# Decoder on one core: constants queued behind the rows, identity products behind the first four turns

## The chip, the cores and the metric

The kernel runs on one core of a Trainium2 chip. Its engines are TensorE (PE in the profile, with its weight loads as PEld), VectorE (DVE), ScalarE (ACT), GpSimd (POOL) and SyncE (SP), which here only issues DMAs. Time is the device time of one execution in microseconds, and the median of several runs is compared.

## The reference

Six layers over `x` of 16 batches x 128 tokens x 128 features, with a context of 77 tokens per batch. Cut to what matters here:

```
x = layernorm(x + relu_attention(x))          # 16 heads of 8, weights relu(q k / sqrt 8), normalized by their sum
x = layernorm(x + cross_attention(ctx, x))    # 16 heads of 64, softmax
x = layernorm(x + expert_ffn(x))              # 16 experts, each takes its top 32 tokens
x = layernorm(x + decayed_mix_and_ffn(x))
x = layernorm(x + cross_attention_2(x, ctx))  # 16 heads of 8, softmax
x = layernorm(x + x @ ternary(weight))
```

The change concerns the loads and the start of the first layer only: `qkv = x @ w_qkv`, then the scores `relu(q k / sqrt 8)` and their product with `v`.

## The kernel before

One program does all 16 batches. Four batches are in flight, each in a slot (`SLOTS = 4`) with its own SBUF tiles and its own two banks of PSUM (`ps0` to `ps3`). Each engine runs a generator per batch, and a written-out string of digits per engine (`ORDERS`) says which batch takes its next step. The order on an engine is thus fixed in the program, and only semaphores decide when a step starts. TensorE begins with the steps 0, 1, 3, 2, which are the first turns of these four batches.

SyncE issues the rows of batches 0 to 3 (`inputs`, 132 KB each: the tokens, the context and 8 more columns), then five pieces of the weights (`wts`) in the order of their use, then waits for the last one and issues sixteen small copies. ScalarE issues three loads before its first work: the first columns of the constants (`cst`: the identity matrix `ident` and `pick`), the weight piece `qkv1`, and the rest of the constants (1841 columns, semaphore `const_loaded`). For `const_loaded` wait GpSimd, before all its work on batches (L338), VectorE ahead of each of the first four L643, and TensorE ahead of seven column turns in batch 0 (L915).

The path of a batch at the start is: `turn` of its rows (L845, called at L905), a copy by ScalarE into `xt` (L420), three projections with `qkv1` (L911 to L913), VectorE's L643, which lays the queries apart by head, the scores in two halves by `group_scores` (L860), on each half a ReLU, shared by ScalarE (L420) and VectorE (L647), and then the sums with the values by `narrow_sums` (L870). The two halves of the scores use the same PSUM banks, so the second waits for the ReLU of the first. ScalarE copies the four `xt` in the order 0, 3, 2, 1, and TensorE's first projections are those of batch 1.

Before the first turn TensorE does two products of 512 columns on zeros (L893, `WARM = 2`), whose result nothing uses.

Of the kernel before, what the change touches and what calls it, by code (L numbers as in the profile page):

```python
# [24 lines left out]
B, S, D = 16, 128, 128  # L25
# [9 lines left out]
BANK = 512  # L35
SLOTS = 4
# [20 lines left out]
def offsets(parts):  # L57
    at, out = 0, {}
    for name, n in parts:
        out[name] = (at, at + n)  # L60
        at += n
    return out, at
# [3 lines left out]
CONST_AT, CONST_COLS = offsets(CONST)  # L66
# [68 lines left out]
def decoder(nc, rows_in, weights, const, out):  # L135
# [3 lines left out]
    with held:  # L139
        def sb(name, cols, dt=F, rows=128):  # L140
            return held.enter_context(nc.sbuf_tensor(name, [rows, cols], dt))
# [6 lines left out]
        def sem(name):  # L148
            if name not in sems:
                sems[name] = held.enter_context(nc.semaphore(name))  # L150
            return sems[name]
# [3 lines left out]
        cst = sb("cst", CONST_COLS)  # L155
# [50 lines left out]
        def mark(name, b):  # L206
            who = HOME[name]
            return sem(f"{who}_done{b % SLOTS}"), b // SLOTS * len(MARKS[who]) + MARKS[who].index(name) + 1

        def did(name, b):  # L210
            who = HOME[name]
            counted[who, b] = counted.get((who, b), 0) + 1
            assert MARKS[who][counted[who, b] - 1] == name, (who, name, counted[who, b])
            return sem(f"{who}_done{b % SLOTS}"), 1

        def loads(b, s):

            return b * (16 // SLOTS) + 16 - s * (16 // SLOTS)
# [5 lines left out]
        def row(name, rows=128):  # L224
            at = CONST_AT[name]
            return cst[0:rows, at[0]:at[1]]
# [54 lines left out]
        @block.sync  # L281
        def _(sp):
            def load(b, s):
                sp.dma_start(inputs[s][:, :], rows_in[bass.ds(b, 1), :, :].rearrange("b p n -> (b p) n")).then_inc(sem(f"x_loaded{s}"), 16)

            def store(b, s):
                sp.dma_start(out[bass.ds(b, 1), :, :].rearrange("b p n -> (b p) n"), res[s][:, :]).then_inc(sem(f"stored{s}"), 16)

            load(0, 0)
            for b in range(1, SLOTS):  # L290
                load(b, b)
            at = WEIGHT_AT[PIECES[0]][1]
            for k, name in enumerate(PIECES[1:]):
                end = WEIGHT_AT[name][1]
                sp.dma_start(wts[:, at:end], weights[:, at:end]).then_inc(sem(f"w_loaded{k + 1}"), 16)
                at = end

            at = WEIGHT_AT["out4"][0]
            sp.wait_ge(sem(f"w_loaded{len(PIECES) - 1}"), 16)
            for g in range(G4):  # L300
                for j in range(4):
                    h = 4 * g + j
                    sp.dma_start(wts[HD * h:HD * h + HD, at:at + D], weights[32 * j:32 * j + HD, at + g * D:at + (g + 1) * D]).then_inc(sem("out4_placed"), 16)

            for b in range(B):
                if b + SLOTS < B:
                    sp.wait_ge(*mark("x_used", b))
                    sp.wait_ge(*mark("f_used", b))
                    sp.wait_ge(*mark("c_turned", b))
                    load(b + SLOTS, b % SLOTS)  # L310
                if b >= SLOTS - 1:
                    sp.wait_ge(*mark("out_ready", b - SLOTS + 1))
                    store(b - SLOTS + 1, (b + 1) % SLOTS)
            for b in range(B - SLOTS + 1, B):
                sp.wait_ge(*mark("out_ready", b))
                store(b, b % SLOTS)
            for s in range(SLOTS):
                sp.wait_ge(sem(f"stored{s}"), 16 * (B // SLOTS))
# [85 lines left out]
        def _(act):  # L404
            first = CONST_AT["pick"][1]
            act.dma_start(cst[:, 0:first], const[:, 0:first]).then_inc(sem("ident_loaded"), 16)
            at = slice(*WEIGHT_AT["qkv1"])
            act.dma_start(wts[:, at], weights[:, at]).then_inc(sem("w_loaded0"), 16)
            act.dma_start(cst[:, first:CONST_COLS], const[:, first:CONST_COLS]).then_inc(sem("const_loaded"), 16)
            act.wait_ge(sem("ident_loaded"), 16)  # L410
            act.activation(ident_r[:, :], row("ident"), ACT.Copy).then_inc(sem("ident_ready"), 1)
            act.activation(pick_r[:, :], row("pick"), ACT.Copy).then_inc(sem("ident_ready"), 1)
# [428 lines left out]
        def _(pe):  # L841
            mm = pe.matmul

            def turn(out_, src):
                return pe.transpose(out_, src, row("ident", src.shape[0])[:, 0:src.shape[0]])  # L845
# [4 lines left out]
            def piece(name, b):  # L850

                if b == 0 or (b < SLOTS and name == PIECES[0]):
                    for k in range(PIECES.index(name) + 1):
                        pe.wait_ge(sem(f"w_loaded{k}"), 16)
# [47 lines left out]
            def q0(b, s):  # L902
                p = ps[s]
                pe.wait_ge(sem(f"x_loaded{s}"), loads(b, s))
                turn(p[:, 0:D], xin[s][:, :]).then_inc(*did("x1_turned", b))  # L905
                yield
                piece("qkv1", b)
                if b >= SLOTS:
                    ready("var_z6", b - SLOTS)
                ready("x1t_ready", b)  # L910
                mm(p[:, 0:D], weight("qkv1", 0, D), xt[s][:, :], start=True, stop=True)  # L911
                mm(p[:, BANK + D:BANK + 2 * D], weight("qkv1", D, 2 * D), xt[s][:, :], start=True, stop=True)
                mm(p[:, BANK + 2 * D:BANK + 3 * D], xt[s][:, :], weight("qkv1", 2 * D, 3 * D), start=True, stop=True).then_inc(*did("qkv1_ready", b))  # L913
                if b == 0:
                    pe.wait_ge(sem("const_loaded"), 16)  # L915
                    for k, name in enumerate(TURNED):
                        r = turn(p[:, BANK + k:BANK + k + 1], row(name, 1))
                    r.then_inc(sem("cols_turned"), 1)
                yield
                ready("q1_apart", b)  # L920
                ready("v1_ready", b)
                group_scores(p, s, 0, own_q, kt, S).then_inc(*did("a1_ready0", b))
                yield
                ready("p1_act0", b)
                ready("p1_dve0", b)
                group_scores(p, s, 1, own_q, kt, S).then_inc(*did("a1_ready1", b))
                yield
                piece("out1", b)
                ready("p1_act1", b)
                ready("p1_dve1", b)  # L930
                for g in range(G4):
                    r = narrow_sums(p, s, v9, 128, g)
                    if g < 3:
                        yield
                r.then_inc(*did("o1_summed", b))
                yield
                ready("cn_ready", b)
                turn(p[:, BANK:BANK + C], junk[s][0:C, :])
                turn(p[:, BANK + C:BANK + 2 * C], cin[s][:, :]).then_inc(*did("c_turned", b))
                yield  # L940
                ready("o1_moved", b)
                turn_sums(p, s).then_inc(*did("o1_ready", b))
                yield
                ready("ct_ready", b)
                mm(p[:, BANK:BANK + C], weight("kv5", 0, D), ct[s][:, C:2 * C], start=True, stop=True)
                mm(p[0:C, BANK + D:BANK + 2 * D], ct[s][:, C:2 * C], weight("kv5", D, 2 * D), start=True, stop=True).then_inc(*did("kv5_ready", b))
                yield
                ready("o1_normed", b)
                turn(p[:, 0:D], oo[s][:, :]).then_inc(*did("o1_turned", b))
                yield  # L950
                ready("o1t_ready", b)
                mm(p[:, 0:D], xt[s][:, :], weight("out1"), start=True, stop=True).then_inc(*did("y1_ready", b))
                yield
                for k in (4, 5, 6, 7, 0, 1, 2, 3):
                    if k % 4 == 0:
                        ready("v5_ready" if k else "var_y1", b)
                    at = k // 4 * BANK + k % 4 * C
                    for c in range(0, 128, COLS):
                        r = mm(p[c:c + COLS, at:at + C], weight("k2", k * 128 + c, k * 128 + c + COLS), ct[s][:, 0:C], start=True, stop=True)
                    if k == 7:  # L960
                        yield
                r.then_inc(*did("k2_ready", b))
                yield
                ready("k2t_ready", b)
                for k in range(2):
                    mm(p[0:C, k * BANK:(k + 1) * BANK], ct[s][:, 0:C], weight("v2", k * BANK, (k + 1) * BANK), start=True, stop=True).then_inc(*did(f"v2_ready{k}", b))
                    yield
# [306 lines left out]
```

## Time and profile before

| | us |
|---|---|
| median of 3 runs | 722.18 |
| all three | 720.54, 722.18, 726.77 |
| profiled execution, its own time | 726.24 |
| its span, first to last instruction | 724.4 |
| TensorE busy | 681.0 (94% of the span) |
| VectorE busy | 533.2 (74%) |
| ScalarE busy | 336.4 (46%) |
| GpSimd busy | 181.1 (25%) |
| mean granted TensorE clock | 0.971 of full speed |

A float32 product appears in the records as two MATMUL entries, a turn (transpose) as one. A granted clock of 1.00 is 2.4 GHz and 0.50 is 1.2 GHz, the two levels that it takes here. The chain of work is followed back from the last instruction: each piece is what the next one had to wait for.

### The profile page before, as it was taken

What the parts mean: (1) busy time and instruction counts of PE and PEld (TensorE: products, weight loads), DVE (VectorE), ACT (ScalarE), POOL (GpSimd) and SP (SyncE); (2) the same over time, 40 slices, a digit from 0 to 9 for tenths busy, and PEclk for the clock granted to TensorE, in tenths of its full rate; (3) what the DMA queues carried; (4) which work ended last, traced back from release to release, by engine and by line L of the source; (5) the groups of instructions that cost most, each with busy time, mean ns of one, the idle gap of its engine ahead of it and who ended that gap; (6) DMA issues with size and microseconds to landing.
All of it is one profiled execution on the core that took longest, in us unless ns stands there. A gap on an engine that the chain in (4) does not pass through costs nothing.

```text
span 724.4 us, 25651 instructions
## 1 busy us (share of the span) xinstructions
PE 681.0 (94%) x10942; PEld 522.1 (72%) x10942; DVE 533.2 (74%) x1872; ACT 336.4 (46%) x912; POOL 181.1 (25%) x530
## 2 busy tenths in 40 slices
PE   6999988999899999899999999999999999989996
PEld 4478866777567788677767788777776778776774
DVE  1584898777567869987677877987767786897753
ACT  1454545533354554553454455454345455445332
POOL 6040011233133201222342301222323320122222
PEclk7799999999999999999999999999999999999995
DMA  9400000000000000000000000000000000000000
GB/s 351 154 11 3 3 2 2 3 2 6 10 16 14 11 2 3 2 3 2 6 13 21 13 3 2 3 2 2 6 2 10 7 2 3 2 2 2 3 1 16
DMA packets 6129, 13.01 MB, mean 18 GB/s; under 512 B 768, under 2 KB 5248, under 8 KB 5376
## 3 DMA queue, kind: packets, MB, share of 16 engines
q1 hardware_dynamic: 5584, 10.17, 3.9%
q8 instruction: 86, 1.41, 0.8%
q10 hardware_dynamic: 432, 1.21, 0.5%
q14 instruction: 27, 0.22, 0.1%
HBM read 10.33 MB, written 1.05 MB: 16 GB/s over the span
## 4 chain that ended last, share of the span: by engine, by line
PE 58%; DVE 29%; POOL 5%; issue 4%; ACT 3%; DMA 1%; SPq 0%; POOLq 0%; DVEq 0%
PE ps L860 7%; PE ps L845 7%; PE ps L1152 4%; PE ps L979 4%; PE ps L870 3%; PE ps L1066 3%; PE ps L1186 3%; DVE big L734 2%; PE ps L1033 2%; PE ps L1009 2%; DVE stats L594 2%; POOL rstd L345 2%; PE ps L994 2%; PE ps L1020 2%; DVE top L733 2%
## 5 line engine op out<-in xcount | busy, mean ns | idle before, releaser
L420 ACT ACTIVATE prob<-ps 128x512 f32<-128x512 f32 (+1 forms) x160 | 121.6, 766 | 122.0 <-PE ps L887 59.4
L344 POOL TENSOR_SCALAR veps<-mv 128x1 f32<-128x1 f32 (+1 forms) x112 | 22.3, 199 | 430.9 <-DVE mv L595 386.6
L420 ACT ACTIVATE xt<-ps 128x128 f32<-128x128 f32 x128 | 34.4, 277 | 87.7 <-PE ps L845 82.1
L497 ACT ACTIVATE prob<-ps,bias 128x128 f32<-128x128 f32 x192 | 54.1, 371 | 37.3 <-PE ps L1066 37.1
L345 POOL TENSOR_TENSOR rstd<-veps,half_exp 128x1 f32<-128x1 f32 (+1 forms) x112 | 63.6, 568 | 9.3
L621 DVE TENSOR_REDUCE neg_max<-ps 128x8 f32<-128x616 f32 x64 | 50.6, 791 | 9.9 <-PE ps L860 5.0
L1066 PE MATMUL ps<-wts,prob 128*32 128x128 f32 x1536 | 52.2, 280 | 2.2 <-ACT prob L420 2.1
L420 ACT ACTIVATE big<-ps 128x256 f32<-128x256 f32 (+2 forms) x64 | 25.5, 410 | 57.8 <-PE ps L870 29.8
L1066 PEld LDWEIGHTS ps<-wts,prob 128*32 128x32 f32 x1536 | 40.5, 112 | 10.6 <-ACT prob L420 6.5
L860 PE MATMUL ps<-kt 32*128 32x512 f32 x128 | 37.1, 712 | 2.8 <-DVE prob L647 1.4
L600 DVE TENSOR_SCALAR xs<-zz,mv,rstd 128x128 f32<-128x128 f32 x80 | 28.8, 361 | 13.7 <-POOL rstd L345 10.7
L1020 PE MATMUL ps<-v,prob 77*64 77x65 f32 x1024 | 36.7, 225 | 1.7 <-DVE big L699 1.5
L870 PE MATMUL ps<-prob,v 77*32 77x128 f32 (+1 forms) x1024 | 37.6, 283 | 0.5 <-DVE prob L647 0.2
L1020 PEld LDWEIGHTS ps<-v,prob 77*64 77x64 f32 x1024 | 32.4, 137 | 7.1 <-DVE big L699 3.4
L1152 PE MATMUL ps<-xt,wts 128*128 128x128 f32 x256 | 34.5, 288 | 1.3 <-ACT xt L420 1.1
L1186 PE MATMUL ps<-kt,own_k 32*77 32x128 f32 x512 | 34.9, 275 | 0.8 <-ACT nmt L420 0.4
L1009 PE MATMUL ps<-big,kt 64*77 64x128 f32 x512 | 35.2, 276 | 0.4
L1152 PEld LDWEIGHTS ps<-xt,wts 128*128 128x128 f32 x256 | 31.7, 200 | 3.9 <-ACT xt L420 3.1
L1033 PE MATMUL ps<-wts,prob 128*128 128x128 f32 x256 | 33.2, 280 | 1.3 <-DVE prob L703 1.3
L870 PEld LDWEIGHTS ps<-prob,v 77*32 77x32 f32 (+1 forms) x1024 | 27.0, 112 | 9.9 <-issue 3.8
L647 DVE TENSOR_SCALAR prob<-ps 128x512 f32<-128x512 f32 x32 | 21.7, 684 | 15.7 <-PE ps L860 15.5
L979 PE MATMUL ps<-xt,wts 128*128 128x128 f32 x256 | 33.1, 278 | 0.0
(200 smaller groups left out, 1595.5 us busy)
## 6 DMA issues: line engine op xcount, KB each, us to landing
inputs<-rows_in SPq DMA_DIRECT2D x16, 132.0 KB, 2.2
wts<-weights SPq DMA_DIRECT2D x1, 2048.0 KB, 16.9
wts<-weights SPq DMA_DIRECT2D x1, 1408.0 KB, 19.7
wts<-weights SPq DMA_DIRECT2D x1, 1216.0 KB, 9.9
wts<-weights SPq DMA_DIRECT2D x1, 1032.0 KB, 13.7
wts<-weights SPq DMA_DIRECT2D x1, 1024.0 KB, 11.9
decoded<-res SPq DMA_DIRECT2D x16, 64.0 KB, 1.5
cst<-const ACTq DMA_DIRECT2D x1, 920.5 KB, 7.9
```

The lines of the kernel that those rows point to most:

```text
L345: pool.tensor_tensor(out=rstd[s][0:rows, k:k + 1], in0=veps[s][0:rows, :], in1=half_exp[0:rows, :], op=ALU.pow).then_inc(*did(f"rstd_{name ...
L420: act.activation(dst, src, func, **kw).then_inc(*did(signal, b))
L497: r = act.activation(prob[s][:, cols], p[:, cols], func, bias=bias[layer][:, g:g + 1])
L621: return v.tensor_reduce(neg_max[s][:, 8 * half:8 * half + 8].rearrange("p (a h) -> p a h", a=2), sc, AX.X, ALU.max, negate=True)
L845: return pe.transpose(out_, src, row("ident", src.shape[0])[:, 0:src.shape[0]])
L860: r = mm(p[:, j * BANK:j * BANK + 4 * n], still[s][at, :], own[s][at, :], start=True, stop=True)
L870: r = mm(p[32 * j:32 * j + 32, tile * S:(tile + 1) * S], values[s][0:rows, v0:v0 + 32], prob[s][0:rows, at:at + S], start=(second == 0), s ...
L979: r = mm(p[:, k * S:(k + 1) * S], weight("q2", k * 128, (k + 1) * 128), xt[s][:, :], start=True, stop=True)
L1020: r = mm(p[c:c + HALF_COLS, o0:o0 + 65], prob[s][0:C, i * S + c:i * S + c + HALF_COLS], v65[s][:, h * 65:(h + 1) * 65], start=True, stop=True)
L1066: r = mm(p[32 * j:32 * j + 32, BANK + g * D:BANK + (g + 1) * D], prob[s][:, e * TOPK:(e + 1) * TOPK], weight(f"exp{k}", e * D, (e + 1) * D ...
L1152: r = mm(p[:, k * S:(k + 1) * S], weight("up4", k * 128, (k + 1) * 128), xt[s][:, :], start=True, stop=True)
L1186: mm(p[0:C, c0:c0 + S], own_k5[s][at, g * C:(g + 1) * C], q5t[s][at, :], start=(g == 0), stop=False, skip_group_check=True)
```

## The change

The load of the constants behind `pick` is taken from ScalarE's instructions and put into SyncE's, behind the rows of batches 0 to 3 and ahead of the weight pieces. And on TensorE, in the first step of the batches 0 to 3, two products of the identity matrix with itself follow the turn of the rows. They write 128 columns of the slot's second bank, which the projections overwrite later; nothing reads them.

```
@@ -289,6 +289,8 @@
             load(0, 0)
             for b in range(1, SLOTS):
                 load(b, b)
+            first = CONST_AT["pick"][1]
+            sp.dma_start(cst[:, first:CONST_COLS], const[:, first:CONST_COLS]).then_inc(sem("const_loaded"), 16)
             at = WEIGHT_AT[PIECES[0]][1]
             for k, name in enumerate(PIECES[1:]):
                 end = WEIGHT_AT[name][1]
@@ -406,7 +408,6 @@
             act.dma_start(cst[:, 0:first], const[:, 0:first]).then_inc(sem("ident_loaded"), 16)
             at = slice(*WEIGHT_AT["qkv1"])
             act.dma_start(wts[:, at], weights[:, at]).then_inc(sem("w_loaded0"), 16)
-            act.dma_start(cst[:, first:CONST_COLS], const[:, first:CONST_COLS]).then_inc(sem("const_loaded"), 16)
             act.wait_ge(sem("ident_loaded"), 16)
             act.activation(ident_r[:, :], row("ident"), ACT.Copy).then_inc(sem("ident_ready"), 1)
             act.activation(pick_r[:, :], row("pick"), ACT.Copy).then_inc(sem("ident_ready"), 1)
@@ -903,6 +904,9 @@
                 p = ps[s]
                 pe.wait_ge(sem(f"x_loaded{s}"), loads(b, s))
                 turn(p[:, 0:D], xin[s][:, :]).then_inc(*did("x1_turned", b))
+                if b < SLOTS:
+                    for k in range(2):
+                        mm(p[:, BANK:BANK + S], row("ident"), row("ident"), start=True, stop=True)
                 yield
                 piece("qkv1", b)
                 if b >= SLOTS:
```

On TensorE, the start of the program before, from the two products on zeros to the first projections; `ps0` to `ps3` are the slots of the batches 0 to 3:

```order
L893 MATMUL ps0<-prob0 128x512 x2
L845 MATMUL ps0<-cst,inputs0 128x128
L845 MATMUL ps1<-cst,inputs1 128x128
L845 MATMUL ps3<-cst,inputs3 128x128
L845 MATMUL ps2<-cst,inputs2 128x128
L911 MATMUL ps1<-xt1,wts 128x128
L912 MATMUL ps1<-xt1,wts 128x128
L913 MATMUL ps1<-wts,xt1 128x128
```

The same place in the changed program, whose lines are counted anew (L909 is the identity product):

```order
L894 MATMUL ps0<-prob0 128x512 x2
L846 MATMUL ps0<-cst,inputs0 128x128
L909 MATMUL ps0<-cst 128x128 x2
L846 MATMUL ps1<-cst,inputs1 128x128
L909 MATMUL ps1<-cst 128x128 x2
L846 MATMUL ps3<-cst,inputs3 128x128
L909 MATMUL ps3<-cst 128x128 x2
L846 MATMUL ps2<-cst,inputs2 128x128
L909 MATMUL ps2<-cst 128x128 x2
L915 MATMUL ps1<-xt1,wts 128x128
```

Between two turns now stand two products of the slot that was turned last; nothing else on TensorE changes its place.

On SyncE, the start of the program, as a difference (the weight pieces only have other line numbers):

```order
 L284 DMA inputs<-rows_in 128x264 x4
-L295 DMA wts<-weights 128x2432
-L295 DMA wts<-weights 128x2048
-L295 DMA wts<-weights 128x2064
-L295 DMA wts<-weights 128x4096
-L295 DMA wts<-weights 128x2816
-L303 DMA wts<-weights 8x128 x16
+L293 DMA cst<-const 128x1841
+L297 DMA wts<-weights 128x2432
+L297 DMA wts<-weights 128x2048
```

The load of 1841 columns of constants now stands between the rows and the first weight piece.

## Rows read from the trace of the kernel before

**Rows 1.** The page: busy time of TensorE, and its granted clock in 40 slices.

```profile
PE 681.0 (94%) x10942; PEld 522.1 (72%) x10942; DVE 533.2 (74%) x1872; ACT 336.4 (46%) x912; POOL 181.1 (25%) x530
...
PEclk7799999999999999999999999999999999999995
```

**Rows 2.** The chain of work from 9 to 34 us: start, duration, what.

```profile
2.09 7.61 DMA inputs<-rows_in
...
9.75 0.49 PE ps L845
...
11.06 0.77 PE ps L911 x2
11.83 0.43 PE ps L912 x2
...
13.97 0.83 PE ps L845 x7
...
17.66 2.03 PE ps L860 x4
...
20.55 2.83 PE ps L860 x8
...
23.51 1.08 PE ps L870 x16
...
29.46 1.74 PE ps L870 x56
31.20 1.06 PE ps L860 x4
```

**Rows 3.** Landing of `inputs` in the first 12 us; then the page's DMA issues.

```profile
DMA to landing us min/median/max: 2.5/4.8/7.6
...
wts<-weights SPq DMA_DIRECT2D x1, 1216.0 KB, 9.9
...
cst<-const ACTq DMA_DIRECT2D x1, 920.5 KB, 7.9
```

**Rows 4.** DMA queue of SP, 2 to 4 us: packets, MB, share of 16 engines.

```profile
q1 hardware_dynamic: 307, 0.29, 50.6%
```

**Rows 5.** The DMA queues of ScalarE (q10) and SP (q1), 4 to 6 us.

```profile
q10 hardware_dynamic: 76, 0.53, 75.5%
q1 hardware_dynamic: 89, 0.09, 18.2%
```

**Rows 6.** Busy time by stretch: length, each engine, clock, DMA share, GB/s.

```profile
5.93:9.35 3.42, 0.00 (x0) 0.00 (x0) 0.00 (x0) 0.00 (x0) 0.91 (x28) 1.00 1.02 398
9.35:26.41 17.06, 15.03 (x71) 9.61 (x73) 7.18 (x19) 3.98 (x15) 7.75 (x24) 0.50 0.84 357
10.00:15.00 5.00, 4.37 (x22) 3.76 (x22) 1.99 (x8) 1.19 (x7) 3.26 (x10) 0.50 1.03 435
115.16:118.57 3.41, 3.41 (x58) 2.72 (x60) 3.01 (x14) 1.80 (x6) 0.47 (x1) 0.50 0.02 5
```

**Rows 7.** Timeline of TensorE, at 1 to 5 us and 41 to 49 us: start, duration.

```profile
1.29 3.78 PE L893 MATMUL ps<-prob 128*128 128x512 f32 x4 [1.29 <-POOL prob L323]
4.87 0.63 PE L845 MATMUL ps<-cst,inputs 128*128 128x128 f32 x2
...
41.16 1.88 PE L966 MATMUL ps<-wts,ct 128*77 128x512 f32 x4
...
45.37 3.74 PE L979 MATMUL ps<-xt,wts 128*128 128x128 f32 x32
```

**Rows 8.** Timeline of GpSimd and VectorE, 9 to 21 us: start, duration.

```profile
9.65 0.46 POOL L360 TENSOR_TENSOR xbias<-inputs,cst 128x128 f32<-128x128 f32 x1 [2.81 <-issue]
...
11.64 0.40 DVE L600 TENSOR_SCALAR junk<-inputs,mv,rstd 77x128 f32<-77x128 f32 x1 [0.94 <-POOL rstd L345]
14.00 0.69 DVE L643 TENSOR_TENSOR kt<-ps,own 128x512 f32<-128x512 f32 x1 [1.97 <-PE ps L913]
...
19.71 0.69 DVE L647 TENSOR_SCALAR prob<-ps 128x512 f32<-128x512 f32 x1 [4.22 <-PE ps L860]
```

More of the change, by code:

```diff
@@ L291, in _ @@
                 load(b, b)
+            first = CONST_AT["pick"][1]
+            sp.dma_start(cst[:, first:CONST_COLS], const[:, first:CONST_COLS]).then_inc(sem("const_loaded"), 16)
             at = WEIGHT_AT[PIECES[0]][1]
@@ L408, in _ @@
             act.dma_start(wts[:, at], weights[:, at]).then_inc(sem("w_loaded0"), 16)
-            act.dma_start(cst[:, first:CONST_COLS], const[:, first:CONST_COLS]).then_inc(sem("const_loaded"), 16)
             act.wait_ge(sem("ident_loaded"), 16)
@@ L905, in q0 @@
                 turn(p[:, 0:D], xin[s][:, :]).then_inc(*did("x1_turned", b))
+                if b < SLOTS:
+                    for k in range(2):
+                        mm(p[:, BANK:BANK + S], row("ident"), row("ident"), start=True, stop=True)
                 yield
```

## The prediction, made before the result was known

> **What bounds the kernel now.** I read the page's busy line and clock row first, then the chain of work for the first 34 us, then the DMA queues there, since the change touches nothing later. Over the whole span TensorE is the bound: busy 94%, and the clock row is full but for a few slices, of which the second is the first long one [rows 1]. So the question is how many microseconds earlier the four first batches reach the steady part. The chain of that opening [rows 2] has three links. It waits for the rows of the batches from 2.09 to 9.70. Then TensorE works through turns, the first projections (L911 to L913), the scores (L860) and the weighted sums (L870) almost without a gap until 32.26. And it does the first 17 us of that at half speed: from 9.35 to 26.41 the granted clock is 0.50, 1.2 of 2.4 GHz, while TensorE is busy 15.03 of 17.06 us; in the 3.4 us before, it had done nothing at all, at a clock of 1.00 [rows 6]. The fall follows the idle wait for rows.
>
> Why the rows are late shows in the queues. All four rows are issued by 2.1, but their landing takes 2.5 to 7.6 us; the 920.5 KB of constants, issued by ScalarE meanwhile, land after 7.9 [rows 3], just ahead of GpSimd's first real work at 9.65 [rows 8]. Between 4 and 6 us ScalarE's queue (q10), with the constants in it, has 75.5% of the sixteen engines' time and SP's (q1) 18.2% [rows 5]. The rows are small packets that take turns with 7 KB ones (0.53 MB in 76).
>
> **Part 1: the constants move to SP, behind the rows.** ScalarE issues one DMA less, in a stretch in which it then waits for the identity anyway. SP issues one more behind the four rows, so each weight piece is issued some half a microsecond later; the engines' time is full until past 20 us, so only the order of the bytes matters. Rows: by 4 us SP's queue had moved some 330 of 512 row packets (307 of them between 2 and 4, in 1.01 us of engine time, 50.6% of two microseconds [rows 4]); the other 180 take 180 x 1.01 / 307 = 0.6 us alone. With the landing of 2.5 us that the fastest row needed [rows 3] from an issue at 2.1, I take all rows landed at 5.0 (bounds 4.6, and 9.7, if nothing changes). Constants: 0.94 MB at 435 GB/s [rows 6] is 2.2 us, so they land at 7.3 instead of 9.5. Who waits for them: GpSimd, whose first real work (9.65) leads over 2.4 us to the end of the first normalized context on VectorE (11.64 + 0.40), and VectorE's L643 of batch 0 behind it, 0.69 [rows 8]. That path now ends at 7.5 + 2.4 + 0.7 = 10.6. TensorE waits for the constants too, at the seven column turns, which it reaches later than 7.3. The first weight piece, issued near 2.6, landed 9.9 later, at 12.5 [rows 3]; everything ahead of it is the same number of bytes, so it stays there, and its first user (L870) comes at some 15 in the sum below: covered by 2 us or more, and if that cover went, each microsecond late would cost one.
>
> **Part 2: the eight identity products.** A full 128 x 128 x 128 product is two records: 0.43 us at the low clock (L912 in [rows 2]) and 3.74 / 16 = 0.23 at the full one (L979 in [rows 7]). Together 3.4 us at the low clock, 1.9 at the full one. Until 5.93 the profile has no clock event; the two opening products of 512 columns took 3.78 us, twice the 1.88 of two such (L966) later [rows 7], so that stretch ran at the low clock, and the work of L893 lifted it. That work is unchanged, so I keep the rise at 5.93. TensorE then runs: turn 0 at 4.87 and its two products at the low clock to 5.93; turns 1, 3, 2 (one record each, half a product, so 0.11) with two products each, 3 x 0.57 = 1.7, to 7.65. The products sit on the path of the next turn, but the last pair lies beside ScalarE's copies: from the end of the last turn (10.24) to the first L911 (11.06) went 0.82 us [rows 2], so turn 2, done at 7.2, gives L911 at 8.0. Without the products L911 would come near 6.3, but the 10.6 above would hold the scores anyway: the products' 1.7 us on the path are mostly swallowed there.
>
> **Sum.** Before, the first L911 starts at 11.06 and the first L860 of the chain at 17.66. After, at the full clock: two groups of three products from 8.0, 6 x 0.23 = 1.4; the column turns, 0.83 before, 0.45 to 0.83 now, I take 0.6; two groups, 1.4. That gives 11.4, later than 10.6, so TensorE sets it: 6.2 us gained. From there to the end of the last L860 (32.26) went 14.6 us before. At the full clock: eight pairs of L860, at 1.06 when alone [rows 2] and some 0.85 back to back (half of the 1.42 to 2.03 per pair at the low clock is 0.71 to 1.0), 6.8 to 8.5; 96 records of L870, the first 16 at half of 1.08 and 80 in 0.79 + 1.74 or so, 3.1; and the wait of 0.86 for VectorE between the first pair's end and 20.55 [rows 2]. That is 10.8 to 12.5, in which VectorE's ten remaining 0.69 us steps (L643, L647 [rows 8]) fit. Gain there 2.1 to 3.8, taken 2.7 because every pair still waits for its own half of ReLU. In all **8.9 us** (8.3 to 10.0). After that nothing of the change is left and the order is fixed, so I carry the lead to the end: TensorE's 94% [rows 1] leaves little to lose it in.
>
> The profiled execution took 726.24 us by its own time, 1.8 beyond its span of 724.4; the sum gives 717.3 for it. The median of the runs is 722.18, 4 us less. The profiled one has three lone stretches like the one at 115.16 [rows 6], 3.41 us with a busy TensorE at the low clock, each worth up to 1.7 us; I take it that the median run had fewer. **Forecast: 722.18 - 8.9 = 713.3 us.**
>
> **The rivals.**
> A. *The clock falls again in the L860 stage.* That stage puts only 32 rows of the array to use, and with faster products TensorE waits more for VectorE and ScalarE. For: before, from 9.35 the clock stayed at 0.50 through some 7 us of nearly gapless products and L860 pairs and rose only at 26.41; and it fell at 115.16 after no long idle [rows 6]. Against: at the full clock the same L860 and L870 work from 26.41 to 32.26 held it (the clock row's third slice on [rows 1]). Five or six pairs at 1.42 to 2.03 instead of 0.85 to 1.06 cost 3.5 to 5 us: **717.5**.
> B. *The rows land late though alone.* Then the constants are not the cause of the wait but a part of it. If each engine takes the eight large packets of the constants between row packets, at 0.28 us or so each (75.5% of 16 engines for 2 us over 76 packets is 0.32 [rows 5]), they delayed the rows by at most 8 x 0.3 = 2.4 us, and the rows land at 7.3, the constants at 9.5. The path over GpSimd then ends at 12.8, 1.4 us after the 11.4 of the sum: **714.7**. The Trainium skill's page DMA: Bandwidth & Descriptors (Queues, rings and completion order) has each engine take turns between the queues by whole packets, which is this mechanism; by that rule 714.7 rather than 713.3.
> C. *The clock is not up when the rows come.* All products cost 0.43; from 4.87 four groups of 0.21 + 0.86 end at 9.1, projections and columns take 5.2 + 0.8, the scores start at 15.2, a gain of 2.5: **719.7**. The Trainium skill's page TensorE: Matmul & The Clock Gate (Part 4, on transposes) says that transposes do not count as activity for the clock; by that rule the identity products carry the level between the turns and the turns alone would not, which speaks for the change and against C. No row here separates a turn from a product.
> D. *Slower.* The rows still land at 9.7, for a reason other than the constants, and the constants, now queued behind them, land 2.2 us later, at 11.9. GpSimd and VectorE's first contexts then end at 11.9 + 2.4 + 0.7 = 15.0, and TensorE adds two products behind each of two late turns, 4 x 0.43 = 1.7, of which 0.8 lies beside ScalarE's copies: L860 starts 0.9 us later, **723.1**. It decides if the last row lands after some 9.5.
>
> **How the numbers follow.** Forecast 0.45 (711.5 to 715.5), A 0.28 (716 to 719), B 0.12, C 0.08, D 0.04, and 0.03 for a lead lost or gained later. The range for 8 in 10 is 710.5 to 719.5: it takes in the forecast's bounds, A, B, and two or so lone low stretches more or fewer in the median run. One per cent of 722.18 is 7.2 us, about what a measurement of this kernel can tell from no change: faster than 714.96 has most of the forecast's case, half of B and a little of A, 0.49; within 1% 0.48; slower by more than that 0.03, since D's mechanism is under 1% and would need three lone low stretches on top.
>
> **What the new profile would show.** Landing of the four rows within 3.5 us, the constants near 7.3, no idle of TensorE over 1 us between 5 and 11, the first L911 near 8.0, the first L860 pair near 11.4, the last one ending near 23.4, and the clock at 1.00 in the slices after the first. If L860 pairs at the low clock show between 12 and 24, it is A; a DMA wait ahead of the third turn past 7, B; turns a microsecond apart, C. The forecast is wrong altogether if the start is 9 us earlier and the end is not: then a later wait, for DVE or for a row of batch 4 and up, gave it back.

## The result

The changed kernel takes 719.50 us in the median of its first 18 runs, the kernel before 726.59 in 18 runs beside it; the ratio is 0.9922 (95% interval 0.990 to 0.9944). In a later set, twelve further runs gave 719.45 against 725.49, ratio 0.9919 (0.989 to 0.9948). One run of each kernel among the 18 was a slow one (827.62 before, 931.86 changed), which hardly moves a median and is left out of the ratio. By the ratios the change gains 0.8%, some 5.7 us, where 8.9 us were forecast; the medians by themselves lie 7.1 and 6.0 us apart. The 722.18 from which the forecast was counted was the median of three early runs; the median of more is 3.3 to 4.4 us higher, which is why a smaller gain still ends at the upper edge of the range.

The profiled execution took 720.48 us (span 718.4). Its page, the granted clock in 40 slices:

```profile
PE 680.0 (95%) x10958; PEld 523.4 (73%) x10958; DVE 532.5 (74%) x1872; ACT 337.1 (47%) x912; POOL 181.6 (25%) x530
...
PEclk9999999999999999999999999999999999999985
```

The low clock of the second slice [rows 1] is gone, and the last slice but one is lower than before (8 for 9; the last is 5 in both). The chain of work of the changed kernel in the first 34 us (start, duration, what), to be read against [rows 2]:

```profile
5.07 0.21 PE ps L846
5.29 0.85 PE ps L909 x4
6.14 0.21 PE ps L846
6.35 0.85 PE ps L909 x4
7.21 0.18 PE ps L846
7.39 0.44 PE ps L909 x4
7.83 0.12 PE ps L846
...
8.57 0.46 PE ps L915 x2
...
10.15 0.52 PE ps L846 x7
...
12.20 1.08 PE ps L861 x4
...
14.14 2.13 PE ps L861 x8
16.27 0.57 PE ps L871 x16
16.85 3.07 PE ps L861 x16
...
22.53 1.06 PE ps L861 x4
```

No DMA is left in it. The four turns follow each other with their products between, the first projections start at 8.57 instead of 11.06, the first scores at 12.20 instead of 17.66, and the last scores end at 23.59 instead of 32.26. That is 8.7 us. The landing times of the four rows, then the page's DMA issues, against [rows 3], and SP's queue from 4 to 6 us, against [rows 5]:

```profile
DMA to landing us min/median/max: 2.5/3.0/3.3
```

```profile
wts<-weights SPq DMA_DIRECT2D x1, 1216.0 KB, 8.4
...
cst<-const SPq DMA_DIRECT2D x1, 920.5 KB, 5.4
```

```profile
q1 hardware_dynamic: 239, 0.68, 105.1%
```

The slowest row lands after 3.3 us instead of 7.6. Between 4 and 6 us SP's queue fills the engines (105.1%) and moves 0.68 MB, which is 339 GB/s.

Where the 8.7 us go is seen on SyncE's timeline, which has the issues of the stores (start, duration of the issue; four or eight in a row are merged). Of the kernel before, the first, the ninth and the last four:

```profile
179.24 0.34 SPq L287 DMA_DIRECT2D decoded<-res  x1
521.44 0.34 SPq L287 DMA_DIRECT2D decoded<-res  x1
714.53 8.20 SPq L287 DMA_DIRECT2D decoded<-res  x4
```

Of the changed kernel:

```profile
170.52 0.34 SPq L287 DMA_DIRECT2D decoded<-res  x1
512.66 0.34 SPq L287 DMA_DIRECT2D decoded<-res  x1
708.57 8.19 SPq L287 DMA_DIRECT2D decoded<-res  x4
```

The lead is 8.72 at the first store, 8.78 at the ninth and 5.96 at the last four. The other stores between the first and the twelfth lead by 8.6 to 9.1. Both programs run the same instructions there. What differs is the clock. Busy time by stretch, first of the kernel before:

```profile
693.31:709.08 15.77, 14.30 (x218) 10.61 (x216) 7.19 (x21) 6.35 (x13) 3.50 (x9) 1.00 0.01 2
709.08:724.40 15.32, 8.43 (x58) 5.30 (x54) 6.42 (x25) 2.50 (x6) 3.71 (x10) 0.50 0.06 18
```

and of the changed one, the opening's full clock, two lone stretches, and the end:

```profile
7.23:106.21 98.98, 91.54 (x1565) 71.65 (x1564) 73.68 (x242) 49.10 (x132) 21.75 (x61) 1.00 0.20 77
106.21:109.63 3.42, 3.42 (x47) 2.56 (x50) 3.15 (x14) 1.41 (x3) 0.90 (x2) 0.50 0.02 5
498.75:502.16 3.41, 3.25 (x16) 3.14 (x16) 1.35 (x2) 0.72 (x3) 0.04 (x1) 0.50 0.02 5
693.31:718.40 25.09, 18.23 (x158) 13.96 (x156) 8.46 (x32) 5.26 (x11) 4.47 (x12) 0.50 0.04 11
```

The changed kernel spends its last 25.1 us at 1.2 GHz, the kernel before its last 15.3, and of the 25.1 TensorE is busy in 18.2.

### The profile page after: what moved, and what is told of

It reads as the page before. It is cut to its first block, busy times and chain, and to the rows that moved or that the text cites. A ratio compares the mean times of both kernels' runs of the same rounds, so it can differ in the third digit from the quotient of the medians.

```text
span 718.4 us, 25683 instructions
## 1 busy us (share of the span) xinstructions
PE 680.0 (95%) x10958; PEld 523.4 (73%) x10958; DVE 532.5 (74%) x1872; ACT 337.1 (47%) x912; POOL 181.6 (25%) x530
## 4 chain that ended last, share of the span: by engine, by line
PE 60%; DVE 28%; POOL 5%; issue 4%; ACT 3%; POOLq 0%; DVEq 0%
PE ps L846 7%; PE ps L861 7%; PE ps L983 4%; PE ps L871 4%; PE ps L1156 4%; PE ps L1190 3%; PE ps L1070 3%; DVE big L735 2%; PE ps L1037 2%; PE ps L1013 2%; POOL rstd L347 2%; PE ps L998 2%; DVE stats L595 2%; PE ps L1024 2%; DVE top L734 2%
## 5 line engine op out<-in xcount | busy, mean ns | idle before, releaser
L1070 PEld LDWEIGHTS ps<-wts,prob 128*32 128x32 f32 x1536 | 40.2, 111 | 10.6 <-ACT prob L421 6.6
L1190 PE MATMUL ps<-kt,own_k 32*77 32x128 f32 x512 | 37.5, 288 | 0.5 <-ACT nmt L421 0.4
L861 PE MATMUL ps<-kt 32*128 32x512 f32 x128 | 34.6, 637 | 2.8 <-DVE prob L648 1.4
L1156 PE MATMUL ps<-xt,wts 128*128 128x128 f32 x256 | 34.3, 287 | 1.3 <-ACT xt L421 1.1
L1190 PEld LDWEIGHTS ps<-kt,own_k 32*77 32x77 f32 x512 | 30.1, 151 | 6.4 <-ACT nmt L421 2.5
L888 PE MATMUL ps<-nmt,pick_r 64*77 64x128 f32 (+1 forms) x512 | 33.8, 251 | 0.0
```

The costliest lines, as they stand in the source:

```text
L861: r = mm(p[:, j * BANK:j * BANK + 4 * n], still[s][at, :], own[s][at, :], start=True, stop=True)
L1070: r = mm(p[32 * j:32 * j + 32, BANK + g * D:BANK + (g + 1) * D], prob[s][:, e * TOPK:(e + 1) * TOPK], weight(f"exp{k}", e * D, (e + 1) * D ...
L1156: r = mm(p[:, k * S:(k + 1) * S], weight("up4", k * 128, (k + 1) * 128), xt[s][:, :], start=True, stop=True)
L1190: mm(p[0:C, c0:c0 + S], own_k5[s][at, g * C:(g + 1) * C], q5t[s][at, :], start=(g == 0), stop=False, skip_group_check=True)
```

## The experiments

One profile of each kernel can't tell a loss from chance, so several kernels were traced more than once. All traces are summed in a table at the end of this section.

**The changed kernel again.**

> The changed kernel once more, beside the others on the same chip. Up to the issue of the first stored batch (179.24 us before, 170.52 in the changed kernel) the lead is 8.7 us in every execution, since the opening has no chance in it. Theory T (the lead is kept to 512 us and then part of it is lost because the clock falls earlier in the last 30 us): the end differs from run to run with the time that the clock spends at 0.50, about half a microsecond of span for each such microsecond, and the opening does not. Rival R (a later wait, for VectorE or for a load, gives the lead back): the lead is smaller at some store between 170 and 512 us.

Median 719.45, ratio 0.9919 (0.989 to 0.9948). The first store came at 171.17, the ninth at 512.97, the last at 716.77. The lead is 8.07 at the first store and no store from there to the ninth shows a smaller one, so a later wait as in R is out. But "no chance in the opening" was wrong: here the clock fell at 14.4, in the scores, for 6.8 us.

**The constants alone** (the identity products left out):

```
                 turn(p[:, 0:D], xin[s][:, :]).then_inc(*did("x1_turned", b))
-                if b < SLOTS:
-                    for k in range(2):
-                        mm(p[:, BANK:BANK + S], row("ident"), row("ident"), start=True, stop=True)
```

> Only the constants move; no identity products. Theory T1 (rows early is what counts, the products' 1.7 us on the path are mostly swallowed by the wait for GpSimd's contexts): first L915-like projection at 6.3 to 7, then TensorE waits for the constants at the column turns until about 8.1, scores start at 10.9 to 11.5, and if the clock stays up the first store is issued 0.3 to 1 us earlier than with the products (169.5 to 170.2). Rival T2 (the products hold the clock): without them TensorE is idle enough between 5.5 and 8 that the clock is at 0.50 in a stretch between 7 and 20; the scores then start at 13 or later and the first store comes at 172 to 176.

Median 719.03, ratio 0.9924 (0.9895 to 0.9954): the whole gain of the change. TensorE's timeline:

```profile
6.68 0.46 PE L912 MATMUL ps<-xt,wts 128*128 128x128 f32 x2 [0.69 <-ACT xt L421]
...
7.87 0.39 PE L914 MATMUL ps<-wts,xt 128*128 128x128 f32 x2
9.46 0.59 PE L846 MATMUL ps<-cst 1*128 1x1 f32 x7 [1.20 <-DMA cst<-const]
...
12.37 1.13 PE L861 MATMUL ps<-kt 32*128 32x512 f32 x4 [0.78 <-DVE kt L644]
14.38 2.50 PE L861 MATMUL ps<-kt 32*128 32x512 f32 x8 [0.89 <-DVE prob L648]
```

The projections start 1.9 us earlier than with the products, as T1 had it, and then TensorE waits for the constants and for VectorE's contexts behind them; the scores start at 12.37, no earlier. That is what "swallowed" meant, and the constants, landed at 9.4 in this trace and not at 7.3, are why there was so much to swallow. The clock then fell as T2 had it:

```profile
15.83:26.07 10.24, 10.24 (x100) 5.45 (x100) 5.43 (x10) 3.87 (x10) 2.13 (x7) 0.50 0.74 314
```

and the first store came at 173.35. Both theories were right on a part of the opening, and neither on the whole run.

But this is one execution. In x1_const_only, the same program, the constants landed at 7.9, and the scores started 1.5 us earlier:

```profile
10.86 1.13 PE L861 MATMUL ps<-kt 32*128 32x512 f32 x4 [0.50 <-DVE kt L644]
```

There the clock did not fall and the first store came at 168.69, the earliest of all. In the five traces without the products the constants landed at 7.9, 8.2, 8.5, 9.4 and 9.6 and the scores started at 10.86, 11.09, 11.97, 12.37 and 12.50 (the third had its first projections at the low clock); with two products behind each turn they landed at 8.0 to 8.7 and the scores started at 11.60 to 12.13. So the products are not swallowed when the constants come early: the scores then start 0.7 to 1.3 us later for them. The two traces with the latest constants are also the two with 10.2 us at the low clock, so T2's fall may as well come with the longer wait for the constants as with the missing products; no run separates the two.

**The products alone** (the constants stay with ScalarE):

```
                 turn(p[:, 0:D], xin[s][:, :]).then_inc(*did("x1_turned", b))
+                if b < SLOTS:
+                    for k in range(2):
+                        mm(p[:, BANK:BANK + S], row("ident"), row("ident"), start=True, stop=True)
```

> Only the identity products; the constants stay with ScalarE. The rows of batches 2 and 3 land near 9.7 as before. T1: the products of the first two turns fill 5 to 6.9, the clock still has an idle stretch until 9.7; if it falls, the kernel is 0.9 to 1.7 us slower than before in the opening (two late turns, 1.7 us of products, 0.8 of it beside the copies), first store at 180 to 181. T2: the products hold the clock through the gap, projections and scores run at the full clock from 10 on, and the first store comes at 173 to 175.

Median 724.75, ratio 1.0004 (0.9972 to 1.0036): no change. The clock fell at 8.5 in the wait for rows, but rose at 15.33, where the kernel before had to wait until 26.41:

```profile
9.90 1.06 PE L908 MATMUL ps<-cst 128*128 128x128 f32 x4
...
12.36 0.64 PE L915 MATMUL ps<-xt,wts 128*128 128x128 f32 x2
...
15.76 0.39 PE L915 MATMUL ps<-xt,wts 128*128 128x128 f32 x2
```

The products after the late turns run straight on into the projections, with hardly a gap, and the step from 0.64 to 0.39 is the clock. The first store came at 175.22, 3.4 us before the mean of the kernel before, yet the median gained nothing: this execution had two lone stretches and 25.2 us at the low clock at the end, which gave its 3.4 us back. Whether the others did the same was not traced.

**Four products behind each turn** (`range(4)` for `range(2)`).

> The changed kernel with four identity products behind each of the four turns instead of two. The clock rises near 7 in either case, so eight more products cost 8 x 0.23 to 0.43 = 1.8 to 3.4 us. If the products lie on the path (scores start when TensorE gets there) the scores start at 14 to 15 instead of 12.2 and the first store is issued 1.8 to 3 us later, at 172.3 to 173.5. If a wait for GpSimd or for the constants covers them, less than 1 us.

Median 721.14, ratio 0.9953 (0.9921 to 0.9986); against the 719.45 of the changed kernel beside it, 1.7 us more. The scores started at 13.31, 1.2 to 1.7 later than with two. The dose is now on the path: eight more products, 1.9 to 3.4 us, of which some half was covered. The first store at 173.81 is 3.4 later than the mean of the changed kernel. The clock fell for 3.4 us in the scores too, but a fall as long did not delay the first store of e7_again (170.03), so about half of the 3.4 us stays unexplained.

**Products at the end.** One identity product ahead of each half of the last attention's scores, for the last four batches:

```
+                    if b >= B - SLOTS:
+                        mm(p[:, BANK - S:BANK], row("ident"), row("ident"), start=True, stop=True)
                     group_scores(p, s, half, own_k5, q5t, C).then_inc(*did(f"s5_ready{half}", b))
```

> The changed kernel with one identity product more ahead of each half of the scores of the last attention, in the last four batches (8 products, 1.9 us at the full clock). T: those steps use 32 rows of the array and the clock falls there, 25 us before the end in most profiles, and two thirds of what follows is bound by TensorE at 0.50. If the products hold the clock to the point where TensorE idles (some 15 us before the end), the last stretch takes 201 to 202 us instead of 203.7 in spite of their own 1.9 us, and the median falls by 1 to 2.5 us below the changed kernel's 719.5. If they do not hold it, the last stretch takes 204 to 205.5 and the median rises by 1 to 2 us.

Median 721.65, ratio 0.9949 (0.9923 to 0.9976): 2.2 us more than the changed kernel. The last stretch took 204.79 although the low clock at its end was shorter, 19.4 us:

```profile
690.00:698.20 8.20, 7.23 (x92) 5.69 (x92) 4.37 (x14) 2.83 (x6) 1.90 (x5) 1.00 0.01 2
698.20:717.60 19.40, 12.52 (x107) 8.84 (x106) 6.42 (x25) 4.07 (x9) 3.71 (x10) 0.50 0.05 14
```

Other traces with 19.4 to 20.2 us at the low clock took 202.2 to 202.7 there, so in this one trace the products cost some 2 us and more than a shorter low stretch gives.

**Products at the scores instead of the turns**, on the kernel with the constants alone:

```
+                if b < SLOTS:
+                    mm(p[:, BANK:BANK + S], row("ident"), row("ident"), start=True, stop=True)
                 group_scores(p, s, 0, own_q, kt, S).then_inc(*did("a1_ready0", b))
```

and the same ahead of the second half.

> The constants behind the rows as in the change; the eight identity products not behind the turns but one ahead of each of the eight score pairs (L860) of the first four batches. In the two profiles of the changed kernel the clock fell once in just this stage and once not; with the constants alone it fell for 10.2 us. T3 (the products are worth something only where the clock is about to fall): no low stretch between 12 and 24, or 3.4 us of it at most; each product costs 0.23 us unless TensorE waits there anyway; first store at 170.0 to 171.5. Rival (a product in that stage only costs time and the clock falls at random): low stretch of 3.4 to 10 us in spite of them and first store at 172 to 175.

Median 729.61, ratio 1.0053 (1.0021 to 1.0085): slower than before, and the rival was too mild. The clock fell at 14.69 in spite of the products and stayed low for 20.5 us with TensorE never idle:

```profile
14.69:35.20 20.51, 20.51 (x132) 9.87 (x128) 5.60 (x10) 4.83 (x13) 2.00 (x7) 0.50 0.45 183
```

Against the constants alone (719.03) it is 10.6 us more. Eight products cost 3.4 us at most (0.43 each at the low clock); work that fills 20.5 us at half the clock would take some 10 at the full one, an estimate that covers the rest.

**More traces of the same kernels.** Of the kernel before:

> The kernel before, once more, for its trace: the profile shown so far is one execution. If theory T holds in the form 'the lead is 8.7 us in every execution', the first store is issued near 179.2 again, and the last stretch (from the ninth store to the last) takes 200.9 us or, where the clock falls near 25 us before the end as in four of the five profiles of changed kernels, some 203.7. Rival V (the profile shown was a late one): the opening of the kernel before varies with the moment at which the clock falls and rises; the first store then comes anywhere from 176 to 179.5, and the mean lead of the change in the opening is 6 to 7 us instead of 8.7.

> As the run before it: a third trace of the kernel before. V says that the first stores of the three differ by more than 1 us and that the clock's low stretch in the opening differs in length; T says that they agree within 0.3 us and the last stretches differ.

> As the two runs before it: a fourth trace of the kernel before, to see how long the low stretch of the opening is and where the clock falls at the end.

Of the constants alone and of the changed kernel:

> The constants alone once more, for its trace. If the products behind the turns do hold the clock through the scores, the first store comes near 173.4 again, with a low stretch of 7 to 14 us in the opening; if that stretch was chance, it comes between 170 and 172.

> The changed kernel a third time, for its trace. Opening: first store at 170.2 to 171.5, with 0 to 7 us at the low clock. End: the last stretch takes 203.8 us if the fall 25 us before the end belongs to this kernel, and 200.6 to 202.5 as in the four traces of the kernel before if it is chance.

> The changed kernel a fourth time, as the run before it. With four traces of each kernel the lead can be split by stretches: opening about 7.7 us, the middle and the end the rest.

> Constants alone, third trace. Theory L (with products behind the turns the last stretch is 203.8 us in five traces of six, without them 200.6 to 202.5 in all seven, so the products' gain in the opening is handed back at the end): first store 171 to 173.5, last stretch under 202.6 again. Rival C (the last stretches are chance): 203.8 appears here too, in about every second trace.

> Constants alone, fourth trace: as for the one before it. L: last stretch under 202.6; C: 203.8 in every second trace.

> Constants alone, fifth trace: as for the two before it. If all three stay under 202.6, L stands; one at 203.8 makes C at least as likely.

> The changed kernel, fifth trace. L: first store 170 to 171.2, last stretch 203.8. C: any of 200.6 to 203.8.

Per trace, in us: the first store, from it to the ninth, from that to the last, how many lone low stretches of 3.41 us lie between the first store and the ninth, and for how long the clock was low in the opening and at the end. The traces are from several chips: b1 to b3 and e4 from one, e0 to e3 and x1 to x4 from a second, e5 to e8 from a third, on which the kernel before had medians of 726.34, 725.49 and 725.33. For the rows before and after no chip is on record. A difference between kernels in the table may in part be one between chips.

```
                        1st store   to 9th   to last   lone   low, opening   low, end
before                    179.24    342.20    200.96      2          17.1         15.3
b1_before                 177.56    340.87    202.47      0           (*)         20.0
b2_before                 179.67    340.40    202.26      0          23.9         19.5
b3_before                 177.86    340.76    200.60      0          17.1         15.3
after                     170.52    342.13    203.77      1             0         25.1
e0_again                  171.17    341.79    203.80      1           6.8         25.2
e7_again                  170.03    344.31    202.38      2           3.4         19.8
e8_again                  169.95    341.84    203.74      1             0         25.0
x4_again                  170.19    340.99    201.92      0             0         18.7
e1_const_only             173.35    340.38    202.18      0          10.2         19.4
e6_const_only_again       171.19    342.20    201.50      2           3.4         15.8
x1_const_only             168.69    342.24    200.80      2             0         15.2
x2_const_only             170.16    341.91    202.34      1        0 (**)         20.2
x3_const_only             173.46    340.37    202.72      0          10.2         19.9
e2_products_only          175.22    342.15    203.78      1           6.8         25.2
e3_four_products          173.81    341.83    203.81      1           3.4         25.1
e4_tail_products          170.16    340.66    204.79      0           3.4         19.4
e5_products_at_scores     181.90    340.95    202.17      0          20.5         19.4
```

(*) In this trace the first clock event is a rise at 27.08, and the products before it have the length of the low clock, so the low stretch was the whole opening; the page shows 1.00 for it and a mean of 0.986. (**) Here the first event is a rise at 10.17; in the other traces but b1 it comes between 4.1 and 7.2.

Means of the three columns: before (four traces) 178.58, 341.06, 201.57; changed (five) 170.37, 342.21, 203.12; constants alone (five) 171.37, 341.42, 201.91. So V was right in that the opening varies, and right on the direction, while the mean lead there is still 8.2 us. Of it the changed kernel loses 1.2 us in the middle and 1.5 at the end, in stretches with the same instructions. Both columns follow the clock. From the first store to the ninth, the eight traces without a lone low stretch took 340.4 to 341.0, the six with one 341.8 to 342.2, and the four with two 342.2 to 344.3 (three of them 342.2). The means rest on few traces: without e7_again (344.31) the middle of the changed kernel is 341.69, and half of the 1.2 us is gone. L predicted well for the constants alone (no 203.8 in five traces), but x4 with 201.92 and e7 with 202.38 break it for the changed kernel. With products behind the turns the last stretch took 203.7 or more in five traces of seven (e4 left out), without them in none of ten. That is much for chance, but it was noticed in these same traces, the one new trace made to test it (x4) went against it, and no mechanism was found that would tie the two.

## Why the prediction was right and wrong

**What bounds it: right.** The start waited for rows, the rows for the constants, and the clock fell after the idle wait. Moving the constants alone gives the whole 0.8%.

**Part 1, rows: right** (landed by 5.4 in the trace shown, forecast 5.0; B's slow landing did not occur). The slowest row landed 4.3 us sooner after its issue than in the trace before. Over all traces of the two kernels it took 7.2 to 7.6 us before and 3.3 to 4.3 in the changed kernel, 3.7 less in the mean, and with the products alone 7.5, so it was the constants that had held it back. That is more than the 2.4 us that B worked out from [rows 5] for eight large packets on each engine between the packets of the rows. The Trainium skill's page DMA: Bandwidth & Descriptors (Queues, rings and completion order) has each engine take turns between the queues by whole packets. The direction of the trace agrees with it; why the delay is larger than the 2.4 us is open. **Part 1, constants: the term was too small.** 7.3 was forecast, from 0.94 MB at 435 GB/s right behind the rows; they landed at 8.0 to 8.7 in the changed kernel and at 7.9 to 9.6 with the constants alone. The 435 was the rate between 10 and 15 us; between 4 and 6 the full engines moved 339. The path over GpSimd ended accordingly at 10.9 (changed kernel), not 10.6. TensorE was later still in the changed kernel, so this cost nothing there.

**Part 2, the products: right in price, wrong in worth.** They cost what was said (0.43 and 0.22 each). The clock rose at 7.23 and not at the 5.93 that the forecast kept because the work before it was unchanged; that made the second pair slow too, and the scores began at 12.2 against 11.4. The moment of the rise is not fixed by the program: it came at 4.13 to 7.23 in the five traces of the changed kernel. Nor were they needed to carry the clock between the turns, as C weighed: with the constants alone it stayed at 1.00 from its rise at 4.77 to 5.77 until 15.01 or later in four traces of five (in the fifth it rose only at 10.17). The forecast priced the change as one, and did not ask what the products gave. Measured, they make the opening more even (169.95 to 171.17 in five traces, against 168.69 to 173.46 without) and 1.0 us shorter in the mean, which is no more than five traces each with such a scatter can tell from nothing, and nothing is left of it at the end: 719.45 with, 719.03 without.

**The sum for the opening: right.** 8.9 (8.3 to 10.0) forecast, 8.7 in the trace shown, 8.2 in the mean of all. That it is so close in the trace shown is in part luck: to the start of the scores the gain was 5.5 and not 6.2, from there to the end of the last scores 3.2 and not 2.7.

**Rival A came true in part** and cheaper: in the changed kernel the clock fell in the scores in two traces of five, for 3.4 and 6.8 us, and cost 1.2 us at most (171.17 against 169.95). With the constants alone it fell in three of five, for 3.4 to 10.2 us. Of C a part came true in the trace shown, where the clock rose only after the second pair of products; D did not happen.

**The step that failed** is "the order is fixed, so I carry the lead to the end". The order is fixed, but how fast it runs is not. The clock's lone low stretches and the length of the low clock at the end differ from run to run, and what they take differs between these kernels by 2.7 us in the mean of the traces (1.2 in the middle, 1.5 at the end). 8.2 less 2.7 is 5.5; the ratio of the runs says 5.7, their medians 6.0 and 7.1. Whether the products or chance lie behind that is open: the totals with and without products agree within the interval of some 0.3% each.

**The second step that failed** is the base. I took the profiled 726.24 for a run with more lone low stretches than the median run. It did have more (three, where b1 to b3 have none), but its total was a typical one: b1 to b3 took 724.73, 726.17 and 723.06, and of the 18 runs the median is 726.59, and the three shown beforehand happened to hold two of the fast ones. A forecast of 8.9 from 726 would have said 717, 2 us from the result.

## What to carry to other kernels

Small transfers that the first work waits for should stand alone in front: one large transfer with 7 KB rows on a second queue took three quarters of the engines' time for a while and held the last rows back by some 4 us (7.2 to 7.6 against 3.3 to 4.3 to landing); moving one line gave that back, and with it the clock. Filler products are worth trying only with the whole run timed: behind the turns they made the opening more even and the run no shorter, and eight of them in a stage of narrow products made it slower than before. And a lead at the start is not a lead at the end where the clock is not steady: take several traces of each kernel and compare them by landmarks before a gain under 1% is put down to anything.

## What the runs showed of the hardware

- The mean granted clock can mislead. Where the first event of a trace is a rise at 27.08, everything before counts as 1.00: that run has a mean of 0.986 and took 724.73 us, while one with 0.978 took 723.06. The length of a known product tells the level, here 0.63 to 0.64 us of a projection at the low clock and 0.39 at the full one.
- In the stage of the scores, whose products use 32 rows of the array, a fallen clock can stay low though TensorE is never idle: 10.24 of 10.24 us busy with the constants alone, 20.51 of 20.51 with products among the scores. It need not: in e7_again it rose in the same stage after 3.42 of 3.42 us busy, in e0_again after 6.82 of 6.82. Nor does it take an idle wait to fall: before the fall at 693.31 of the changed kernel TensorE was busy for 3.28 of 3.41 us. What decides it was not found. With full products just behind the turns it rose from 0.50 at 15.33 with TensorE busy since 9.6 but for short gaps.
- The last stretch follows the low clock at its end closely: 15.2 to 15.8 us of it go with 200.6 to 201.5 us, 18.7 to 20.2 with 201.9 to 202.7, and 25.0 to 25.2 with 203.7 to 203.8 (e4 left out), some 0.3 us for each. From the first store to the ninth, one lone low stretch goes with about 1.2 us more.
